# The routing stage of a mixture-of-experts kernel: slot table built tile by tile from the picks' one-hots

### Which function is being tuned?

```python
x = L0_attn_x                                    # (4, 256, 512), so 1024 rows of 512
mod = (_silu(L0_c) @ L0_wmod).reshape(L0_c.shape[0], 6, 1, -1)
sa, ca, ga, sb, cb, gb = (mod[:, i] for i in range(6))
ga = (2 * (ga >= 0) - 1) * jnp.maximum(jnp.abs(ga), 0.25)      # gb likewise
h = _layernorm(x, axis=-1) * (1 + ca) + sa
x = x + ga * _L0_attn_ref(h, w1, w2, b2, sparse_mask)          # gelu(h @ ((w1 @ w2.T) * mask) + b2)
h = _layernorm(x, axis=-1) * (1 + cb) + sb
x = x + gb * _L0_ffn_ref(h, gate_w, expert_w, expert_b)

def _L0_ffn_ref(x, gate_w, expert_w, expert_b):                # 32 experts, 512 x 512 each
    logits = xf @ gate_w.T
    w, idx = jax.lax.top_k(logits, 2)
    w = jax.nn.softmax(w, axis=-1)
    combine = zeros((T, 32)).at[arange(T)[:, None], idx].add(w)
    # out = sum over experts of combine[:, e, None] * (xf @ W_e.T + b_e)
```

### What was edited?

The slot table of the 32 expert columns is made of the picks' one-hots directly: `hot` times the row's number on GpSimd (tiles 0 to 5, then 6 and 7), and slot one-hots of the rank itself (`place_rows`, `hot_rows`, in the same two parts). Gather and scatter numbers are two halves of one 64-column product; an empty slot gets its out-of-range number by an offset that is added back. The overflow columns are made only in the branch taken when some expert has over 96 rows. The gates' shares (now on VectorE), the overflow count and the last gain row (`bound_gain(GB)`, its store and its broadcast) stand behind the slots in program order. `ranks(0, 6)` stands ahead of the last two tiles' logits. Of the lines removed in VectorE's program (L796 to L843) only a part is repeated in the diff, and of `over_rows` only the head.

```diff
@@ -44,6 +44,7 @@
 DIV_MUL, DIV_SHIFT = 683, 16
 NOV = (K * T - 1) // S
 NCOL = 56
+OVC = NCOL - E
 RING = 10
 TURNS = E // RING
 REST = E % RING
...
+        place_i = raw[:, 2, 128:128 + 3 * K * NT].bitcast(I32).rearrange("p (a k n) -> p a k n", a=3, k=K)
+        based = raw[:, 2, 512:512 + K * NT * E].rearrange("p (k n e) -> p k n e", k=K, n=NT)
+        over_one = raw[:, 2, 1024:1024 + K * NT * OVC].rearrange("p (k n m) -> p k n m", k=K, n=NT)
+        gather_at, scatter_at = slot_at[:, 0, :], slot_at[:, 1, :]
 
         ring_y = [g[0:S, n, :] for n in range(4)] + [act[0:S, t, :] for t in range(PAIR)] + [
             h2[0:S, 1, :]] + [y_more[0:S, n, :] for n in range(3)]
...
-            "p (r m) -> p r m", m=NCOL)
-        col_one = g[:, 2:4, :].rearrange("p a d -> p (a d)")[:, 0:K * NT * NCOL].rearrange(
-            "p (r m) -> p r m", m=NCOL)
+
+        col_hot = attn_hi[:, 0:2, :].rearrange("p c d -> p (c d)")[:, 0:K * NT * 2 * E].rearrange(
+            "p (k n a m) -> p k n a m", k=K, n=NT, a=2)
+        over_hot = attn_hi[:, 0:2, :].rearrange("p c d -> p (c d)")[:, 0:K * NT * 2 * OVC].rearrange(
+            "p (k n a m) -> p k n a m", k=K, n=NT, a=2)
@@ -513,17 +516,13 @@
             copy_h2t(7)
             a.wait_ge(x2_ready, NT)
             a.dma_start(b_exp, bexp).then_inc(bexp_landed, 16)
-            a.wait_ge(gains_ready, 2)
-            a.dma_start(mod_rows[GB], row_of[GB]).then_inc(mod_stored[GB], 16)
             a.wait_ge(exp_in, 1)
             s.activation(w_tmp[:, 1, :], w_tmp[:, 0, :], ACT.Exp).then_inc(exp_done, 1)
-            a.wait_ge(mod_stored[GB], 16)
-            a.dma_start(bc[:, GB, :, :].rearrange("p b d -> p (b d)"),
-                        mod_rows[GB:GB + 1].rearrange("a b d -> a (b d)").broadcast_to([P, NB * D])
-                        ).then_inc(mod_landed[GB], 16)
             for h in range(2):
                 a.wait_ge(share_t_done, h + 1)
                 s.copy(share_t[:, h * 512:(h + 1) * 512], ps_t[0:E, 2 + h, :]).then_inc(share_t_read, 1)
+            a.wait_ge(gains_ready, 2)
+            a.dma_start(mod_rows[GB], row_of[GB]).then_inc(mod_stored[GB], 16)
 
             def rows_hi(e0, u):
                 a.wait_ge(g_used, e0 + u + 1)
@@ -554,6 +553,10 @@
             for k in range(2):
                 a.wait_ge(g_used, k + 1)
                 s.copy(column_part(ht_hi, k), gathered_t(k)).then_inc(xt_hi_done, 1)
+            a.wait_ge(mod_stored[GB], 16)
+            a.dma_start(bc[:, GB, :, :].rearrange("p b d -> p (b d)"),
+                        mod_rows[GB:GB + 1].rearrange("a b d -> a (b d)").broadcast_to([P, NB * D])
+                        ).then_inc(mod_landed[GB], 16)
             with a.Fori(0, TURNS) as i:
                 for u in range(RING):
@@ -696,6 +699,22 @@
                                     ).then_inc(picks_ready, 1)
                     v.wait_ge(picks_ready, m + 1)
 
+            def place_rows(n0, n1):
+
+                v.wait_ge(ranks_done, n1)
+                n = slice(n0, n1)
+                rank_k = ps_m[:, 1, n0 * E:n1 * E].rearrange("p (n e) -> p n e", e=E).unsqueeze(1).broadcast_to(
+                    [P, K, n1 - n0, E])
+                link(d.tensor_tensor(ranked[:, :, n, :], rank_k, hot[:, :, n, :], ALU.mult))
+                link(d.tensor_reduce(place[:, :, n], ranked[:, :, n, :], AX_X, ALU.add))
+
+            def hot_rows(n0, n1):
+                for k in range(K):
+                    d.tensor_tensor(row_hot[k][:, n0:n1, :],
+                                    iota[:, 0:S].unsqueeze(1).broadcast_to([P, n1 - n0, S]),
+                                    place[:, k, n0:n1].unsqueeze(2).broadcast_to([P, n1 - n0, S]), ALU.is_equal
+                                    ).then_inc(row_hot_ready, 1)
+
             link(d.memset(before[:, 0, :], 0.0))
             for h in range(2):
                 for j in range(SPLIT):
@@ -703,6 +722,12 @@
             v.wait_ge(x_landed[0], 16)
             for n in range(NT // 2):
                 norm_stats(mv, n, stats_done)
+            v.wait_ge(consts_landed, 16)
+            for a_ in range(2):
+                for k in range(K):
+                    d.tensor_scalar(row_id[:, a_, k, :], pair_id[:, k, :],
+                                    -1.0 - EMPTY - (T * k if a_ == 0 else 0), None, ALU.add
+                                    ).then_inc(ids_ready, 1)
             v.wait_ge(mask_landed, 16)
             mask_attn(0)
@@ -770,83 +795,41 @@
             scale_rows(7)
             pick(5)
             pick_hot(2)
-            bound_gain(GB, 1)
+            place_rows(0, 6)
             pick(6)
+            v.wait_ge(y_done, NT)
+            hot_rows(0, 6)
             pick(7)
             pick_hot(3)
-
-
             d.tensor_tensor(w_tmp[:, 0, :], top[:, :, 1], top[:, :, 0], ALU.subtract).then_inc(exp_in, 1)
+            place_rows(6, 8)
+            hot_rows(6, 8)
+
+            v.wait_ge(exp_done, 1)
+            link(d.tensor_scalar(w_tmp[:, 2, :], w_tmp[:, 1, :], 1.0, None, ALU.add))
+            link(d.reciprocal(weight[:, 0, :], w_tmp[:, 2, :]))
+            link(d.tensor_tensor(weight[:, 1, :], w_tmp[:, 1, :], weight[:, 0, :], ALU.mult))
+
+            v.wait_ge(table_done, 1)
+            d.tensor_scalar(slot_at[:, :, 0:E], ps_t[0:S, 0, 0:2 * E].rearrange("p (a m) -> p a m", a=2), EMPTY,
+                            None, ALU.add).then_inc(slots_ready, 1)
+            for k, dst in enumerate((share, share_tmp)):
+                link(d.tensor_tensor(dst, hot[:, k], weight[:, k, :].unsqueeze(2).broadcast_to([P, NT, E]),
+                                     ALU.mult))
+            d.tensor_tensor(share, share, share_tmp, ALU.add).then_inc(share_ready, 1)
 
             v.wait_ge(total_done, 1)
             link(d.tensor_scalar(over_i[:, 0, :], ps_m[0:E, 0, 0:P], float(S - 1), float(DIV_MUL),
                                  ALU.add, ALU.mult))
             link(d.tensor_scalar(over_i[:, 1, :], over_i[:, 0, :], DIV_SHIFT, None, ALU.arith_shift_right))
             d.tensor_scalar(over[:], over_i[:, 1, :], -1.0, 0.0, ALU.add, ALU.max).then_inc(over_ready, 1)
-            v.wait_ge(exp_done, 1)
-            link(d.tensor_scalar(w_tmp[:, 2, :], w_tmp[:, 1, :], 1.0, None, ALU.add))
-            link(d.reciprocal(weight[:, 0, :], w_tmp[:, 2, :]))
-            d.tensor_tensor(weight[:, 1, :], w_tmp[:, 1, :], weight[:, 0, :], ALU.mult
-                            ).then_inc(weight_ready, 1)
+            bound_gain(GB, 1)
             v.wait_ge(base_done, 1)
             d.tensor_copy(over_base[:], ps_m[:, 0, 0:E + 1]).then_inc(base_read, 1)
             d.tensor_copy(over_end[:], ps_m[0:E, 0, 64:65]).then_inc(base_read, 1)
             v.wait_ge(base_read, 2)
-
-            v.wait_ge(ranks_done, NT)
-            base = over_base[:, 0:E].unsqueeze(1).broadcast_to([P, NT, E])
-            link(d.scalar_tensor_tensor(out=rank[:], in0=base, scalar=float(T),
-                                        in1=ps_m[:, 1, 0:NT * E].rearrange("p (n e) -> p n e", n=NT),
...
-            f_rank, f_chunk, f_over, f_row, f_is, f_col, f_sum = (place_f[:, i] for i in range(7))
-            link(d.tensor_copy(place_i[:, BOTH], place[:]))
-            link(d.tensor_scalar(place_i[:, RANK], place_i[:, BOTH], T - 1, None, ALU.bitwise_and))
...
-            for k in range(K):
-                r = slice(k * NT, (k + 1) * NT)
-                d.tensor_tensor(col_one[:, r, :], iota[:, 0:NCOL].unsqueeze(1).broadcast_to([P, NT, NCOL]),
-                                f_col[:, k, :].unsqueeze(2).broadcast_to([P, NT, NCOL]), ALU.is_equal
-                                ).then_inc(col_one_ready, 1)
...
-            v.wait_ge(table_done, 1)
-            link(d.tensor_scalar(slot_f[:, 0, :], ps_t[0:S, 0, 0:NCOL], 0.0, EMPTY, ALU.is_equal, ALU.mult))
-            link(d.scalar_tensor_tensor(out=slot_f[:, 1, :], in0=ps_t[0:S, 0, 0:NCOL], scalar=-1.0,
-                                        in1=slot_f[:, 0, :], op0=ALU.add, op1=ALU.add))
...
-            d.tensor_tensor(gather_at[:], slot_f[:, 1, :], slot_f[:, 2, :], ALU.add).then_inc(slots_ready, 1)
-            d.tensor_copy(scatter_at[:], slot_f[:, 1, :]).then_inc(slots_ready, 1)
-
             link(d.tensor_scalar(over_cmp[:], iota[0:E, 0:NOV], over_end[:, 0:1], None, ALU.is_ge))
             d.tensor_copy(over_count[:], over_base[0:1, E:E + 1]).then_inc(owner_ready, 1)
-            v.wait_ge(owner_done, 1)
-            d.tensor_scalar(over_expert[:], ps_y[0:1, 0, 0:NOV], float(E - 1), None, ALU.min
-                            ).then_inc(owner_ready, 1)
 
@@ -856,14 +839,17 @@
                                 ).then_inc(xt_lo_done, 1)
 
             rows_lo(0, 0)
+            v.wait_ge(owner_done, 1)
+            d.tensor_scalar(over_expert[:], ps_y[0:1, 0, 0:NOV], float(E - 1), None, ALU.min
+                            ).then_inc(owner_ready, 1)
             rows_lo(0, 1)
-            v.wait_ge(mod_landed[GB], 16)
```

(152 more changed lines are left out.)

11 lines of the change are left out of this document (removed).

### What does the profiler show before the change?

One profiled execution on the slowest core, in us unless ns is written; L12 is line 12 of the kernel. 1 busy time (PEld: TensorE's weight loads), 2 busy tenths in 40 slices (PEclk: granted clock), 3 DMA queues, 4 the chain that ended last, 5 costly groups with the idle time before them and its releaser, 6 DMA issues.

```text
span 268.2 us, 3229 instructions
## 1 busy us (share of the span) xinstructions
PE 203.4 (76%) x896; PEld 136.4 (51%) x896; DVE 198.6 (74%) x296; ACT 141.6 (53%) x223; POOL 141.0 (53%) x125
## 2 busy tenths in 40 slices
PE   0599999996876589441999999999999999950000
PEld 0484363644665477241667767677676776720000
DVE  0654763479999996871287989979899798924993
ACT  3402566496423012100298989889898898702420
POOL 0001010706998600346876878778787573663671
PEclk9999999998896555555599999999999999985555
DMA  6999807998153489902359999999999631029932
GB/s 163 399 392 384 323 0 286 424 356 330 60 195 98 176 288 381 396 5 66 95 156 359 334 328 377 354 368 351 383 372 339 257 123 38 20 69 328 363 149 100
DMA packets 19373, 66.96 MB, mean 250 GB/s; under 512 B 3424, under 2 KB 3552, under 8 KB 14624
## 3 DMA queue, kind: packets, MB, share of 16 engines
q1 hardware_dynamic: 15064, 57.29, 58.1%
q0 software_dynamic: 4096, 8.40, 9.4%
q10 hardware_dynamic: 200, 1.12, 1.0%
HBM read 60.47 MB, written 10.52 MB: 265 GB/s over the span
## 4 chain that ended last, share of the span: by engine, by line
PE 62%; DVE 20%; DMA 7%; issue 5%; ACT 3%; SPq 1%; POOLq 0%; DVEq 0%; ACTq 0%
PE ps_m L1063 11%; PE ps_m L1061 11%; PE ps_m L1062 11%; PE ps_m L1072 7%; PE ps_t L1214 5%; PE ps_t L1119 3%; DMA raw<-y_rows 2%; PE ps_y L1228 2%; DMA raw<-in_w2t 2%; DVE h L676 2%; DVE w_lo L607 2%; DVE raw L906 2%; DVE h L674 2%; PE ps_t L1061 2%; DVE stats L615 2%
## 5 line engine op out<-in xcount | busy, mean ns | idle before, releaser
L607 DVE TENSOR_TENSOR w_lo<-raw,w_hi 128x1024 fp32r<-128x1024 f32 x56 | 70.6, 1286 | 14.2 <-ACT w_hi L417 14.2
L417 ACT CAST w_hi<-raw 128x1024 fp32r<-128x1024 f32 x56 | 57.0, 1052 | 6.8 <-DMA raw<-in_w 3.0
L1061 PE MATMUL ps_m<-w_hi,ht_hi 128*96 128x512 f32 x128 | 52.9, 413 | 0.0
L1063 PE MATMUL ps_m<-w_hi,ht_lo 128*96 128x512 f32 x128 | 51.2, 400 | 0.0
L1062 PE MATMUL ps_m<-w_lo,ht_hi 128*96 128x512 f32 x128 | 51.1, 399 | 0.0
L854 DVE TENSOR_TENSOR ht_lo<-ps_t,ht_hi 128x384 fp32r<-128x384 f32 x32 | 17.7, 552 | 12.2 <-ACT ht_hi L556 6.7
L939 POOL TENSOR_SCALAR rstd<-mv 128x1 f32<-128x1 f32 (+1 forms) x10 | 5.1, 508 | 41.0 <-DVE mv L616 41.0
L1063 PEld LDWEIGHTS ps_m<-w_hi,ht_lo 128*96 128x96 f32 x128 | 21.1, 165 | 9.1 <-issue 0.6
L1062 PEld LDWEIGHTS ps_m<-w_lo,ht_hi 128*96 128x96 f32 x128 | 21.2, 166 | 6.8 <-issue 0.5
L1061 PEld LDWEIGHTS ps_m<-w_hi,ht_hi 128*96 128x96 f32 x128 | 21.2, 165 | 7.0
L1072 PE MATMUL ps_m<-raw,c_silu 128*4 128x512 f32 x48 | 21.4, 592 | 0.1
(11 more groups left out here) (143 smaller groups left out, 410.5 us busy)
## 6 DMA issues: line engine op xcount, KB each, us to landing
raw<-in_wexp SPq DMA_DIRECT2D x26, 1024.0 KB, 10.1
raw<-in_wmod SPq DMA_DIRECT2D x6, 1024.0 KB, 13.8
bc<-in_wexp SPq DMA_DIRECT2D x6, 1024.0 KB, 10.3
raw<-y_rows SPq DMA_DIRECT2D x8, 512.0 KB, 7.8
bc<-mod_rows SPq DMA_DIRECT2D x3, 1024.0 KB, 7.2
xs<-in_x SPq DMA_DIRECT2D x2, 1024.0 KB, 12.8
h_rows<-h SPq DMA_DIRECT2D x8, 256.0 KB, 2.1
out<-xs SPq DMA_DIRECT2D x8, 256.0 KB, 2.5
```

The lines of the kernel that those rows point to most:

```text
L417: s.copy(w_hi[:, u % 2, c, :], slot3(slot)[:, c, :]).then_inc(hi_ready, 1)
L607: d.tensor_tensor(w_lo[:, j % 2, c, :], slot3(slot)[:, c, :], w_hi[:, j % 2, c, :].bitcast(F32), ALU.subtract).then_inc(lo_ready, 1)
L1061: t_.matmul(out_, l_hi(c), r_hi(c), start=(c == 0), stop=False)
L1063: ins = t_.matmul(out_, l_lo(c), r_hi(c), start=False, stop=(c == NC - 1))
```

### What were the times without the change?

| what | value |
|---|---|
| time, median of 3 runs | 269.69 us |
| span of the profiled execution | 268.2 us |
| PE busy | 203.4 us (76%) |
| DVE busy | 198.6 us (74%) |
| ACT busy | 141.6 us (53%) |
| POOL busy | 141.0 us (53%) |
| L1119, the gate's logits on PE | 64 matmuls, 13.3 us |
| L831, slot one-hots on DVE | 2 instructions, 1.69 us each |
| L1203, the table's matmuls on PE | 16, 1.46 us and 1.45 us for each 8 |
| L981, gathers in the trace | first at 121.98 us |

### What did the forecast say?

A serial, mostly VectorE chain of 18.1 us before the first gather delays the TensorE-bound expert loop; the first gather comes 8.8 us earlier, at 113.2 us, and nearly all survives: 261.0 us, 8 times in 10 between 259.3 and 263.0 us.

### Did it help?

The edit saved 3.5% of the run time.

The changed kernel takes 260.4 us (median of 4 runs, 259.78 to 260.75) against 269.74 us for the kernel before (4 runs, 269.43 to 269.85). The ratio is 0.9648 with a 95% interval of 0.9631 to 0.9665, so 9.3 us are gained.

What follows compares the result with a forecast made beforehand.

Steps and rivals of the forecast that it cites:

- the serial chain from the last picks to the first gather: Ahead of the expert loop, mostly VectorE, 18.1 us before; shortened so that the first gather comes 8.8 us earlier, at 113.2 us.
- The chain sets the end: Expert loop, TensorE at 3.1 us an expert: whatever starts it earlier moves the end by as much; nearly all 8.8 us survive.
- The new order: Ahead of the last logits: ranks(0, 6) now stands there, a cost of about 1.6 us of TensorE against the gain.
- the slot one-hots of tiles 0 to 5: On VectorE ahead of the last pick: priced at 2.4 us, in place of 2.2 us of gain arithmetic.
- The last pick: End of the tile loop, before the last one-hots and counts: forecast at 106.8 us.
- The deferred work: VectorE behind the slots: shares, overflow count and gain row, some 5.2 us, fill the first gather's wait, ending about 117.5 us.
- The strongest way to a slower kernel: Around the loop's start: deferred work and late gain row hold ScalarE, broadcast starves weight loads; over 9 us lost, 270.5 us; slower 0.02.
- moving the gain row: VectorE ahead of the last pick: 2.2 us of gain arithmetic leaves, 2.4 us of slot one-hots take its place.
- The clock: TensorE at the loop's start: the clock stays low for the first expert, as before.

### Why was the prediction right?

The main cause of the 9.3 us is that the serial chain from the last picks to the first gather became shorter. It took 18.07 us before (103.91 to 121.98 us) and takes 6.45 us now (106.66 to 113.11 us), and everything behind the first gather moves with it. With four of its parts put in again the kernel took 270.73 us, 0.3% more than the kernel before. The parts, each with what its own run or rows showed:

| part, put back on the path | longer chain in the trace |
|---|---|
| all tiles in one part behind the last picks | 2.24 us later first gather (with the last pick 1.69 us earlier) |
| overflow base ahead of the places | 2.54 us |
| slot arithmetic and column one-hots | 3.59 us |
| GpSimd's products beside the slot one-hots | 1.5 us (2 x 1.69 against 0.96 and 0.95 us) |

They add to 9.9 us; with all four put back the first gather came 10.1 us later (123.23 against 113.11 us), and the time by the ratios was 10.3 us longer, (1.003 - 0.9648) x 270 us. The same size stands between the two kernels themselves: from the counts of tiles 4 and 5, which the change leaves as they were, to the first gather it took 21.53 us before (100.45 to 121.98 us) and takes 11.61 us now (101.50 to 113.11 us), 9.92 us less. The kernel with all four put back is no copy of the kernel before, though: its place and the end of its slot arithmetic are 1.04 us shorter and its table 1.31 us longer, so the agreement to some 0.3 us is partly that these two nearly cancel.

**The chain sets the end.** The prediction said that the expert loop is bound by TensorE at 3.1 us an expert and that whatever starts it earlier moves the end by as much. That held: one expert takes 3.10 us in both traces, and the chain from the loop's last experts to the end of the program lies 10.0 us earlier as a whole. In all eight traces of this case, with first gathers from 113.11 to 123.23 us, the time from the first gather to the end of the span, less the first expert's own 3.77 to 5.12 us, is 141.2 to 141.5 us: nothing behind the gather takes up a delay. The times agree where the delay is large against their noise: 10.1 us cost 10.3 us, with 0.7 us to each side. The single delays are too small for them: 2.2, 2.5 and 3.6 us cost 1.0, 1.5 and 3.7 us, with 1.1, 1.2 and 1.7 us to each side, which agrees with a full or a partial loss.

**The new order costs 1.7 us in front of the last pick.** The prediction put ranks(0, 6), about 1.6 us of TensorE, ahead of the last logits, and took this off the gain. The rows agree: 1.62 us, and from the counts of tiles 4 and 5 to the last pick it takes 5.16 us (101.50 to 106.66) instead of 3.46 us (100.45 to 103.91). The two ends of that stretch in the timeline of the kernel before, and then of the changed one:

```profile
100.03 0.42 DVE L695 TENSOR_TENSOR before<-before,prod 128x32 f32<-128x32 f32 x2
...
103.91 0.20 DVE L682 MAX8 top<-ps_t 128x8 f32<-128x32 f32 x1 [0.60 <-PE ps_t L1119]
```

```profile
101.08 0.42 DVE L698 TENSOR_TENSOR before<-before,prod 128x32 f32<-128x32 f32 x2
...
106.66 0.19 DVE L685 MAX8 top<-ps_t 128x8 f32<-128x32 f32 x1
```

**The term that was mis-sized is the slot one-hots of tiles 0 to 5.** The prediction priced them at 2.4 us, three quarters of two instructions of 768 elements at 1.61 us each on the chain (1.69 us each in the timeline) of the kernel before. They took 1.41 us (105.33 to 106.74). The 1.69 us was not the price of the work: it was the price beside GpSimd. With the slot one-hots of all eight tiles in one part and GpSimd idle the same instruction takes 0.96 us, and with GpSimd's 2.86 us of products beside it, 1.69 us again. The Trainium skill, page SBUF — State Buffer, section "SBUF: two separate sides", says that VectorE, when it reads two SBUF inputs, and GpSimd take turns on a shared pair of ports, and that the one that starts first keeps it for its whole instruction. The run with a GpSimd product put beside the one-hots agrees: the one-hot that had begun kept 0.74 us, the next took 1.39 us. So part of the gain came unpriced: the column products of 2.86 us are gone, and the new row products (1.62 us) run where VectorE waits for the ranks anyway.

**From the last pick to the first gather the forecast was 6.4 us, and 6.45 us were measured.** The last pick was forecast at 106.8 us and came at 106.66 us, but this agreement is luck: the one-hots were about 1 us shorter than priced, and the tile loop ran 1.05 us later in this execution because the clock rose 2.0 us later at the start.

**The deferred work is free.** The overflow count, the gates' shares and the gain row, moved behind the slots, were forecast to end at about 117.5 us, before VectorE is needed at 118.1 us; they ended at 116.97 us and VectorE was next busy at 118.17 us, after 1.20 us of idle time. The strongest way to a slower kernel, that late gain row and broadcast would hold ScalarE and starve the weight loads, did not come: VectorE idled 14.2 us in front of the weight splits before and 14.3 us after, ScalarE 6.8 and 6.7 us. But moving the gain row was hardly where the gain came from. With it put back ahead of the last picks the kernel took 260.98 us, not to be told from 260.4 us; in the trace it made the way to the last pick 1.17 us longer, about 1.05 us of that because two of its instructions met GpSimd's products (0.94 for 0.41 us and 1.20 for 0.68 us).

**The clock.** The prediction took it to stay low for the first expert as before. That step missed: in the two profiled executions it rose from 1.2 to 2.4 GHz 4.9 us after the first product and then 2.1 us after it, which gave back 1.28 us; at the start of the kernel the difference went the other way by about as much. At the start TensorE's work is the same in both kernels, and in the eight traces of this case the rise there came between 14.0 and 16.1 us, so it differs between executions and not between kernels. Ahead of the loop TensorE's work is not the same. The first expert took 5.05 us before, 4.87 us with the slot arithmetic put back and 5.12 us with all four parts put back, and 3.77 to 4.50 us in the five kernels without the arithmetic on the path; so a part of the 1.28 us may belong to the shorter chain. With one trace of each kernel that stays open. The Trainium skill, page TensorE: Matmul & The Clock Gate, section "What's actually happening", says that the monitor behind the clock runs free and is not reset when a kernel starts, so that the moment of the rise varies from run to run; the starts, 14.0 to 16.1 us, agree. Four executions of the changed kernel lie between 259.78 and 260.75 us, the two faster with a mean granted clock of 0.868 and 0.865 and the two slower with 0.859 and 0.858. That the two profiled spans differ by 10.0 us and the medians by 9.3 us fits the clock, but no run isolated it.

### What carries over to other kernels?

In a stretch where one engine's short dependent instructions lead to a single release, count each piece of work between the last input and that release and ask whether what is released needs it; what it doesn't need can stand behind it, in the wait that the release itself starts. Work that needs only the early tiles can go into the idle time before the last tile, but price what then stands ahead of that tile (here 1.7 us). Take an instruction's price from a row only after a look at what runs beside it: with GpSimd busy a VectorE row here was up to 2.3 times its price alone (0.94 for 0.41 us).

### What did the runs show of the hardware that was not expected?

- VectorE's is_equal over 768 elements with two broadcast SBUF inputs took 0.96 us with GpSimd idle and 1.69 us beside GpSimd's two multiplies of 448 elements, in two different kernels to the hundredth. A tensor_scalar on 4x512 with one SBUF input went from 0.41 to 0.94 us in the same way.
- With the same TensorE work at the start, begun between 10.04 and 10.67 us, TensorE's clock rose anywhere from 14.0 to 16.1 us in eight executions; between the two profiles compared here this was worth 1 us of time ahead of any change.
